# A four-layer network on one core: routed experts' weights by transfers, a two-pass recurrence input, and smaller edits to norms, routing and scan

## The chip, the cores and the metric

The kernel runs on one core of a Trainium2 chip. The metric is the device time of one execution in microseconds, as the median of several runs. The engines are TensorE (PE), VectorE (DVE), ScalarE (ACT), GpSimd (POOL) and SyncE (SP), which here issues nearly all transfers.

## The reference, cut to what matters

The network has four layers over 16 batches of 256 tokens with 128 features. Each layer is modulated (adaLN): a layer norm without gains, scaled and shifted per batch, feeds a token mixer, and another feeds a routed feed-forward part; both are added with a gate per batch.

```python
h = _layernorm(x, axis=-1) * (1 + ca) + sa
x = x + ga * _L1_attn_ref(h, ...)
h = _layernorm(x, axis=-1) * (1 + cb) + sb
x = x + gb * _L1_ffn_ref(h, ...)
```

The mixers are causal attention in layer 0, banded attention in layer 1, differential attention in layer 2 and a selective state-space recurrence in layer 3. The feed-forward parts are experts chosen by capacity with shared experts (0), the six best of 32 experts and one shared expert (1), the best of 8 experts (2), and a small block of its own with attention and the two best of 8 experts (3). The two that the change touches most, layers 1 and 2, are worked densely by the kernel: every expert sees every token, and a weight that is zero for the experts not chosen multiplies its hidden rows.

```python
combine = zeros((T, 32)).at[arange(T)[:, None], top_idx].add(top_w)
gate, up = split(einsum('th,eih->tei', x, gate_up_proj), 2)
y = einsum('tei,ehi->teh', silu(gate) * up, down_proj)
out = einsum('teh,te->th', y, combine) + shared_out
```

The recurrence of layer 3 has 256 inner channels and 16 states for each. Its inputs come from x by an in-projection, a causal convolution of four taps and Silu; a reduction to 64 + 16 + 16 rows gives dt (after a projection, a bias and a softplus), B and C. For each step the states are `h = clip(max(exp(-exp(A_log) * dt), e^-10) * h + dt * x * B, -10, 10)`, and C reads them out; the result is gated by Silu of z and projected.

## The kernel before

Tokens lie in the free dimension and features on the 128 partitions: `xT` and `hT` are 128 x 4096 in fp32. Most stages walk over 8 chunks of 512 columns (`CH`, `NCH`). `program` (L2865) calls the stages one after the other, and each stage is a block that all five engines enter and leave together, so that nothing of a stage starts before the one ahead has ended. Within a block each engine follows its own written order, and semaphores tie them together. The stages that the change touches are these.

- `norm_stage` (L145), ten times: n0a, n0b, n1a, n1b, n2a, n2b, n3a and n3b centred, n3c and n3d not. A first pass makes means (PE), centres (DVE), squares (ACT), variances (PE) and their logarithms (ACT). A second makes `Exp(-0.5 log)` on ACT in four pieces of 1024 (L215), multiplies on DVE in four pieces of 1024 (L240), and scales and shifts on DVE in 16 batches of 256 (L233; L235 where there is no shift).
- `routing_stage` (L1747): r0, r1, r2 and r3, in two halves of 16 token tiles. PE makes logits (L1823), DVE takes the largest (L1899) and subtracts it (L1900) for both halves, and then works half 0 and half 1 to their weights, which are put into `wT` as rows, one per expert.
- `experts_stage` (L2669): e1 with 16 blocks of two experts each and a shared block, with gate and up; e2 with 16 blocks of half an expert each, without up and with biases; sh0 with shared blocks only. For each chunk and block PE makes gate (L2749), up (L2752) and down (L2761), ACT the function (L2792, L2790), DVE gate times up (L2833) and POOL (for e2 POOL and DVE in turn, L2804, L2849) multiplies by the weight of the block's experts. That weight has to stand on all 128 partitions. The rows of `wT` are loaded as `w_rows` (L2719), cut by `cut` on DVE into three bf16 parts that add up to fp32 (L2815 to L2822), spread by a PE matmul with a matrix of ones `pick` (L2746) and copied by ACT (L2785).
- `ssm_inputs_stage` (L1199), ssm_in: per chunk PE projects x and z, ACT copies x (L1337) and gates z by Silu (L1345), DVE convolves, ACT takes Silu (L1352), PE reduces (L1291), multiplies B by token (L1297) and projects dt (L1304); ACT makes |d| and relu (L1369, L1370), Exp (L1374) and Ln (L1380) with DVE's passes of the softplus between them; dt times x is turned by PE (L1314), copied (L1388) and stored in `tok_rows`. All of a chunk is worked before the chunk after next.
- `ssm_scan_stage` (L1448): 256 steps, which are put into 32 windows of eight. A step works eight batches, two groups at a time: PE turns the decays (L1529) and feeds dt x B (L1517, once for two steps), DVE multiplies (L1642), adds (L1648) and clips (L1653), PE reads out by `c_blk` (L1543). ACT makes decays by 32 Exp a window (L1585). All `tok_rows` are loaded ahead (L1500), in eight transfers into one tile; DVE makes `c_blk` (L1633) once and a block diagonal of B for each window (L1625).
- `ssm_outputs_stage` (L1660): per chunk DVE adds the skip (L1715) and gates (L1722), PE projects (L1704), DVE adds to `xT` (L2883); inputs have two buffers, the results of DVE one.

Of the kernel before, what the change touches and what calls it, by code (L numbers as in the profile page):

```python
# [6 lines left out]
ALU = mybir.AluOpType  # L7
# [7 lines left out]
P = 128  # L15
NBATCH = 16
SEQ = 256
# [127 lines left out]
def norm_stage(nc, name, src, dst, ones_over_d, scale_of, shift_of, centred=True, eps=LN_EPS):  # L145

    with ExitStack() as ctx:  # L149
        st = Stage(nc, ctx, name)  # L150
        PIECES = 4
        sq = [st.sb(f"sq{i}", [P, CH]) for i in range(2)]
        rstd = st.sb("rstd", [P, TOK])
        mean_ps = [st.ps(f"mean{i}", [P, CH]) for i in range(2)]
        var_ps = [st.ps(f"var{i}", [P, CH]) for i in range(2)]
        eps_col = st.sb("eps", [P, 1])
        eps_set, mean_done, centred_done, squared, var_done, logged, inverted, scaled, shifted = (
            st.sem(n) for n in ("eps_set", "mean_done", "centred_done", "squared", "var_done", "logged",
                                "inverted", "scaled", "shifted"))
        block = ctx.enter_context(nc.Block())  # L160

        def chunk(a, c):
            return a[:, bass.ds(c * CH, CH)]

        def chunks(eng, step):
            step(0, 0)
            step(1, 1)
            with eng.Fori(1, NCH // 2) as i:
                step(2 * i, 0)
                step(2 * i + 1, 1)  # L170

        def later(c, n):
            return not isinstance(c, int) or c >= n

        @block.tensor
        def _(pe):
            def variance(c, par):
                pe.wait_ge(squared, after(c, 1, 1))
                if later(c, 2):
                    pe.wait_ge(logged, after(c, 1, -1))  # L180
                pe.matmul(var_ps[par][:, :], ones_over_d[:, :], sq[par][:, :], start=True, stop=True).then_inc(var_done, 1)

            def step(c, par):
                if centred:
                    if later(c, 2):
                        pe.wait_ge(centred_done, after(c, 1, -1))
                    pe.matmul(mean_ps[par][:, :], ones_over_d[:, :], chunk(src, c), start=True, stop=True).then_inc(mean_done, 1)
                if later(c, 1):
                    variance(c - 1, 1 - par)
            chunks(pe, step)  # L190
            variance(NCH - 1, 1)

        @block.scalar
        def _(act):
            act.wait_ge(eps_set, 1)

            def log(c, par):
                act.wait_ge(var_done, after(c, 1, 1))
                act.activation(chunk(rstd, c), var_ps[par][:, :], ACT.Ln, bias=eps_col[:, 0:1]).then_inc(logged, 1)

            def step(c, par):
                if centred:
                    act.wait_ge(centred_done, after(c, 1, 1))
                if later(c, 2):
                    act.wait_ge(var_done, after(c, 1, -1))
                act.activation(sq[par][:, :], chunk(dst if centred else src, c), ACT.Square).then_inc(squared, 1)
                if later(c, 1):
                    log(c - 1, 1 - par)
            chunks(act, step)
            log(NCH - 1, 1)  # L210

            act.wait_ge(logged, NCH)
            for k in range(PIECES):
                piece = rstd[:, k * TOK // PIECES:(k + 1) * TOK // PIECES]
                act.activation(piece, piece, ACT.Exp, scale=-0.5).then_inc(inverted, 1)  # L215

        @block.vector
        def _(dve):
            dve.memset(eps_col[:, :], eps).then_inc(eps_set, 1)
            if centred:  # L220
                with dve.Fori(0, NCH // 2) as i:
                    for par in range(2):
# [14 lines left out]
            for k in range(PIECES):  # L237
# [3 lines left out]
                if k >= 1:  # L241
                    shift(k - 1)
# [956 lines left out]
def ssm_inputs_stage(nc, name, src, dt, dtx, tok_rows, c_rows, w, consts, kept):  # L1199
# [4 lines left out]
    with ExitStack() as ctx:  # L1204
# [34 lines left out]
        def _(sp):  # L1239
# [19 lines left out]
            for stored in (kept_x, kept_z, c_stored, tok_stored):  # L1259
                for i in range(2):  # L1260
                    sp.wait_ge(stored[i], 8 * NCH)
# [1919 lines left out]
```

## Time and profile before

| | us |
|---|---|
| median of three runs (lowest, highest) | 4344.78 (4341.28, 4347.35) |
| the profiled execution | 4346.16 |
| its span | 4344.2 |
| PE busy | 3361.2 (77%) |
| DVE busy | 2182.9 (50%) |
| ACT busy | 1684.9 (39%) |
| POOL busy | 792.8 (18%) |

The mean granted clock of PE is 0.874 of full speed. The span is the time from the first to the last event in the trace of that execution; 2 us lie around it. The shares are means over stages with different limits.

### The profile page before, as it was taken

The page shows a single profiled execution, that of the slowest core. Times are in us where ns is not written, and L with a number is a line of the kernel's source. Part 1 is how long each engine was busy: PE and PEld are TensorE (multiplying, and loading weights), DVE is VectorE, ACT ScalarE, POOL GpSimd, SP SyncE. Part 2 cuts the span into 40 slices and gives each one's busy share as a digit, 9 for nine tenths or more (in the row PEclk, how much of TensorE's full clock was granted, in tenths as well). Part 3 has the DMA queues.
Part 4 walks back from the last instruction along what each step waited for, and adds up shares of the span by engine and source line. Part 5 has one row for each costly group of instructions (what it writes and reads, how often), then busy time and mean ns, then how long its engine had stood idle before and what let it go on. Part 6 is the DMA issues. An engine that isn't in the chain of part 4 may idle for free. (4 is left out here: it accounts for less than half of the span.)

```text
span 4344.2 us, 85004 instructions
## 1 busy us (share of the span) xinstructions
PE 3361.2 (77%) x32673; PEld 1889.1 (43%) x32673; DVE 2182.9 (50%) x4698; ACT 1684.9 (39%) x3292; POOL 792.8 (18%) x800
## 2 busy tenths in 40 slices
PE   4999368768996699949999977987288885499844
PEld 2555245424553344425555533433155552255433
DVE  2665552234444333336555633235299995356452
ACT  2444112122333344414343444547477771334400
POOL 1110017611100244322211202320000000111003
PEclk7999679977987899969999988997599997799957
DMA  2221034202220100022222201002500002122013
GB/s 74 64 57 35 7 109 98 38 29 67 58 56 2 49 0 0 0 46 44 46 47 42 37 1 37 0 5 84 82 1 1 2 1 79 50 64 57 23 48 106
DMA packets 226358, 178.77 MB, mean 41 GB/s; under 512 B 94994, under 2 KB 201244, under 8 KB 221564
## 3 DMA queue, kind: packets, MB, share of 16 engines
q1 hardware_dynamic: 212884, 163.40, 15.0%
q0 software_dynamic: 13120, 10.27, 1.6%
q8 instruction: 268, 4.39, 0.4%
q14 instruction: 86, 0.70, 0.0%
HBM read 111.28 MB, written 59.15 MB: 39 GB/s over the span
## 5 line engine op out<-in xcount | busy, mean ns | idle before, releaser
L601 ACT ACTIVATE att_prob<-att_slot 128x768 f32<-128x768 f32 (+1 forms) x384 | 283.9, 740 | 458.2 <-PE att_slot L494 316.2
L707 DVE TENSOR_REDUCE att_neg<-att_slot 128x6 f32<-128x768 f32 (+1 forms) x384 | 329.7, 862 | 238.6 <-PE att_slot L469 147.0
L1179 DVE TENSOR_REDUCE att_neg<-att_slot 128x6 f32<-128x768 f32 x256 | 244.8, 956 | 226.0 <-PE att_slot L975 222.3
L1100 ACT ACTIVATE att_prob<-att_slot 128x768 f32<-128x768 f32 x256 | 207.6, 811 | 329.2 <-PE att_slot L989 329.1
L2749 PE MATMUL e_g_ps<-main_hT,e_gate_w 128*128 (+1 forms) x528 | 271.3, 597 | 0.0
L2761 PE MATMUL e_out_ps<-e_hid,e_down_w 128*128 128x512 f32 x528 | 266.3, 594 | 0.0
L2785 ACT ACTIVATE e_weight<-e_wb_ps 128x512 f32<-128x512 f32 x192 | 114.6, 597 | 255.5 <-PE e_wb_ps L2746 235.1
L2804 POOL TENSOR_TENSOR e_hid<-e_mid,e_weight 128x512 f32<-128x512 f32 x128 | 162.3, 1268 | 282.0 <-PE e_out_ps L2761 136.6
L2833 DVE TENSOR_TENSOR e_mid<-e_act,e_u_ps 128x512 f32<-128x512 f32 x128 | 87.4, 687 | 225.4 <-PE e_u_ps L2752 209.3
L1642 DVE SCALAR_TENSOR_TENSOR ssm_kept<-ssm_decay_ps,ssm_states 128x256 f32<-128x256 f32 x512 | 189.3, 406 | 8.2 <-PE ssm_decay_ps L1529 7.7
L1648 DVE TENSOR_TENSOR ssm_moved<-ssm_kept,ssm_feed_ps 128x256 f32<-128x256 f32 x512 | 187.5, 403 | 1.4 <-PE ssm_feed_ps L1517 1.2
L452 PE MATMUL att_slot<-att_mask_t,att_ident_b 128*128 128x256 bf16 x768 | 149.9, 277 | 45.4 <-DVE att_neg L707 39.0
L374 POOL MEMSET att_v_pad<- 128x1280 f32 (+1 forms) x6 | 8.9, 1520 | 880.3 <-POOLq L149 880.3
L1585 ACT ACTIVATE main_hT<-dt,ssm_a_neg 128x128 f32<-128x128 f32 x512 | 165.4, 495 | 0.6 <-DVE ssm_a_neg L1629 0.6
L1585 ACT ACTIVATE ssm_decay<-dt,ssm_a_neg 128x128 f32<-128x128 f32 x512 | 165.5, 496 | 0.0
L452 PE MATMUL att_slot<-att_mask_s,att_ident_b 128*128 128x256 bf16 x768 | 154.7, 284 | 3.9 <-DMA att_kst<-stack_rows 2.6
L510 PE MATMUL att_o_ps<-att_prob,att_v_pad 128*32 128x64 f32 (+2 forms) x4096 | 155.9, 284 | 0.3
L2761 PEld LDWEIGHTS e_out_ps<-e_hid,e_down_w 128*128 128x128 f32 x528 | 98.8, 189 | 129.7 <-issue 111.5
L519 PE MATMUL att_o_ps<-att_prob,att_ones 128*32 128x256 f32 (+1 forms) x2560 | 154.2, 350 | 0.0
L1529 PE MATMUL ssm_decay_ps<-main_ident,main_hT 128*128 128x128 f32 x512 | 87.3, 296 | 85.8 <-ACT main_hT L1585 60.2
L1517 PE MATMUL ssm_feed_ps<-ssm_tok,ssm_b_blk 32*128 32x256 f32 x1024 | 149.0, 409 | 0.2
L2749 PEld LDWEIGHTS e_g_ps<-main_hT,e_gate_w 128*128 128x128 f32 x528 | 101.4, 193 | 103.9 <-issue 88.0
(480 smaller groups left out, 7158.8 us busy)
## 6 DMA issues: line engine op xcount, KB each, us to landing
stack_rows<-att_parts SPq DMA_DIRECT2D x192, 96.0 KB, 2.3
att_qst<-stack_rows SPq DMA_DIRECT2D x96, 96.0 KB
att_kst<-stack_rows SPq DMA_DIRECT2D x96, 96.0 KB
att_qst<-stack_rows SPq DMA_DIRECT2D x96, 64.0 KB
att_kst<-stack_rows SPq DMA_DIRECT2D x96, 64.0 KB
e_gate_w<-in_m_gate_w SPq DMA_DIRECT2D x6, 1024.0 KB, 4.9
e_down_w<-in_m_down_w SPq DMA_DIRECT2D x6, 1024.0 KB, 9.2
diff_q<-att_parts SPq DMA_DIRECT2D x64, 96.0 KB, 2.1
```

The costliest lines, as they stand in the source:

```text
L452: pe.matmul(out, ident_b[:, :], mask[:, :], start=True, stop=False)
L510: mm = pe.matmul(o_ps[rows, 0, cols], v[:, t, i, own], pr, start=(j == 0 and t == 0), stop=(j == 3 and t == VT - 1))
L601: act.activation(prob[(k // 2) % 2][:, 2 * (k % 2):2 * (k % 2) + 2, :], x[:, :, 0:SW], ACT.Exp, scale=SCALE).then_inc(sem("exped"), 1)
L707: dve.tensor_reduce(neg[:, 2 * k:2 * k + 2, :], x, AX.X, ALU.max, negate=True).then_inc(sem("maxed"), 1)
L1100: act.activation(prob[(k // 2) % 2][:, 2 * (k % 2):2 * (k % 2) + 2, :], slot_of("t", k)[:, :, 0:SW], ACT.Exp, scale=SCALE).then_inc(sem("e ...
L1179: dve.tensor_reduce(neg[:, :, k, :], x, AX.X, ALU.max, negate=True).then_inc(sem("maxed"), 1)
L1585: e = act.activation(out, of, ACT.Exp, scale=a_neg[:, hf, n:n + 1])
L1642: dve.scalar_tensor_tensor(out=kept[:, g, :], in0=decay_ps[t % 2][:, g, :], scalar=DECAY_MIN, in1=states[:, (t - 1) % W, g, :], op0=ALU.ma ...
L1648: dve.tensor_tensor(moved[:, g, :], kept[:, g, :], feed_ps[t % 4][:, g, :], ALU.add).then_inc(sem("add_done"), 1)
L2749: pe.matmul(g_ps[i % 2][:, :], gate_w[:, i, :], x, start=True, stop=True).then_inc(sem("gate_done"), 1)
L2761: pe.matmul(out_ps[:, :], down_w[:, i, :], hid[i % RING][:, :], start=(i == 0 and not bias), stop=(i == NB - 1)).then_inc(sem("down_done"), 1)
L2804: pool.tensor_tensor(hid[i % RING][:, :], mid[i % RING][:, :], weight[blocks[i] % 2][:, :], ALU.mult).then_inc(sem("weighed"), 1)
```

## The change

It joins edits in six functions.

- Norms: all loops are written out. The second pass makes Exp in eight chunks of 512; DVE multiplies by the norm and the scale in one instruction a batch, and ACT adds the shift by Identity with a bias, where there is one.
- Routing: a half's largest logit and its subtraction come right ahead of that half's work. r1 and r2 issue the weight loads of the experts' stage that follows (`Fetched`).
- Experts: the rows of `wT` are stored in DRAM once (`spread_rows`) and read back by SP, one broadcast over 64 (e1) or 128 partitions (e2) for each chunk and expert, into a ring of four tiles that POOL and DVE multiply by. The pick matmul, its copy on ACT and the cut are gone.
- ssm_in: a first pass over all chunks goes as far as dt before the softplus, which is kept in `dt`; x is kept in `y`. A second pass makes the softplus, with Exp and Ln by four chunks each, and the token rows. B comes out of the reduction as further rows and is transposed by PE. `a_exp`, `a_neg` and the first window's 32 decays move here from the head of the scan.
- Scan: the token rows are read in eight groups of four windows into two tiles, the third and later groups when `fed` frees a tile; the block diagonals of B and `c_blk` are made by POOL.
- ssm_out: written out, three buffers of inputs, two of DVE's results; chunk c is gated ahead of adding chunk c - 1.

The core of the diff:

```diff
 norm_stage
+            for c in range(NCH + 1):
+                if c < NCH:
+                    act.activation(chunk(rstd, c), chunk(rstd, c), ACT.Exp, scale=-0.5).then_inc(inverted, 1)
+                if centred and c >= 1:
+                    shift(c - 1)
...
+            def scale(c):
+                dve.wait_ge(inverted, c + 1)
+                for k in range(PER):
+                    n = PER * c + k
+                    dve.scalar_tensor_tensor(out=batch(dst, n), in0=batch(dst if centred else src, n), scalar=scale_of(n),
+                                             in1=batch(rstd, n), op0=ALU.mult, op1=ALU.mult).then_inc(scaled, 1)
 routing_stage
+            if fetch is not None:
+                fetch.start(sp)
...
-            shift(0)
             for i in range(HALVES):
-                if i == 0:
-                    dve.wait_ge(sem("shifted"), 1)
-                    shift(1)
+                shift(i)
                 dve.wait_ge(sem("exped"), i + 1)
 experts_stage
+                sp.dma_start(spread[:, :], wT[0:experts, :]).then_inc(sem("stored"), 16)
...
+                sp.wait_ge(sem("stored"), 16)
+                for c in range(NCH):
+                    for k in range(picks):
+                        n = picks * c + k
+                        if n >= WRING:
+                            before = n - WRING
+                            sp.wait_ge(sem("weighed"), NB * (before // picks) + last_of[before % picks] + 1)
+                        for j in range(OF):
+                            rows = slice(j * P // OF, (j + 1) * P // OF)
+                            sp.dma_start(weight[k % WRING][rows, :],
+                                         spread[OF * k + j:OF * k + j + 1, c * CH:(c + 1) * CH].to_broadcast([P // OF, CH])
+                                         ).then_inc(spread_in[k % WRING], 16)
...
-                        pe.matmul(wb_ps[:, :], pick[:, blocks[i], :], w_parts[:, bass.ds(c * CH, CH)],
-                                  start=True, stop=True).then_inc(sem("spread"), 1)
...
-                        act.activation(weight[k % 2][:, :], wb_ps[:, :], ACT.Copy).then_inc(sem("weight_copied"), 1)
 ssm_inputs_stage, ACT
+            for c in range(FOUR):
+                exponential(c)
+            for c in range(FOUR):
+                log(c)
+            for c in range(FOUR):
+                exponential(FOUR + c)
+                by_token(c)
+            for c in range(FOUR, NCH):
+                log(c)
+            for c in range(FOUR, NCH):
+                by_token(c)
+            act.activation(a_exp[:, :, :], a_log[:, :, :], ACT.Exp).then_inc(sem("a_done"), 1)
+            act.wait_ge(sem("a_ready"), 1)
+            act.wait_ge(sem("summed"), 2 * NCH)
+            step_decays(act, decay[0], dt, a_neg, 0, range(HF * NS)).then_inc(sem("expd"), 1)
 ssm_inputs_stage, DVE
             for c in range(NCH):
-                if c + 1 < NCH:
-                    convolve(c + 1)
-                softplus(c)
+                convolve(c)
+            for c in range(FOUR):
+                loosen(c)
+            for i in range(2):
+                dve.wait_ge(kept_x[i], 8 * NCH)
+            for c in range(FOUR):
+                softplus(c)
...
 ssm_scan_stage
+            def rows(j):
+                if j >= 2:
+                    sp.wait_ge(sem("fed"), 4 * SOME * (j - 1))
+                of = tok_rows[:, :].rearrange("(b v h p) f -> h p b v f", b=NBATCH, h=2, p=4)
+                for p in range(4):
+                    for h in range(2):
+                        sp.dma_start(tok[j % 2][32 * p + 16 * h:32 * p + 16 * h + 16, :, :],
+                                     of[h, p][:, SOME * j:SOME * (j + 1), :]).then_inc(tok_in[j % 2], 16)
...
+        @block.gpsimd
+        def _(pool):
+            def b_diagonal(v):
+                if v >= 2:
+                    pool.wait_ge(sem("fed"), 4 * (v - 1))
+                if v % SOME == 0:
+                    pool.wait_ge(tok_in[v // SOME % 2], IN_SOME * (v // SOME // 2 + 1))
...
+            b_diagonal(0)
+            pool.wait_ge(sem("c_loaded"), 16 * (1 + GR))
+            pool.tensor_tensor(c_blk[:, :, :], c_of, diag_c[:, :].unsqueeze(1).to_broadcast([P, GR * SEQ, B8]),
+                               ALU.mult).then_inc(sem("c_ready"), 1)
+            for v in range(1, NWIN):
+                b_diagonal(v)
...
-                if tt == 3 and v + 1 < NWIN:
-                    b_diagonal(v + 1)
 ssm_outputs_stage
+            for c in range(NCH):
+                gate(c)
+                if c >= 1:
+                    add(c - 1)
+            add(NCH - 1)
```

## Rows read from the trace of the kernel before

**Rows 1.** Busy time by stretch: start and end, length, the engines, granted clock, DMA share, GB/s.

```profile
core 0: us, PE busy (x) PEld busy (x) DVE busy (x) ACT busy (x) POOL busy (x), PEclk, DMA share, GB/s
1429.00:1453.00 24.00, 0.00 (x0) 0.00 (x0) 2.50 (x5) 0.36 (x1) 0.00 (x0) 0.50 0.76 222
1453.00:1836.00 383.00, 381.46 (x946) 168.36 (x947) 123.79 (x188) 158.19 (x265) 162.27 (x128) 0.99 0.00 0
2617.00:2638.00 21.00, 0.00 (x0) 0.00 (x0) 2.31 (x5) 0.26 (x1) 0.00 (x0) 0.53 0.70 188
2638.00:2889.00 251.00, 246.33 (x592) 104.81 (x592) 75.02 (x116) 125.85 (x193) 82.19 (x64) 0.99 0.00 0
2919.00:3087.00 168.00, 106.87 (x320) 51.80 (x320) 88.86 (x104) 109.58 (x168) 1.86 (x2) 0.74 0.23 81
3087.00:3144.00 57.00, 0.16 (x1) 0.19 (x2) 6.07 (x5) 11.36 (x36) 0.00 (x0) 0.50 0.81 88
3616.00:3682.00 66.00, 29.46 (x33) 9.37 (x34) 27.36 (x49) 0.00 (x0) 0.00 (x0) 0.62 0.38 129
```

**Rows 2.** Timeline of n0a: start, duration, engine, line, operation, tiles, idle before.

```profile
52.25 2.36 DVE L240 TENSOR_TENSOR main_hT<-main_hT,n0a_rstd 128x1024 f32<-128x1024 f32 x2 [5.13 <-ACT n0a_rstd L215]
...
59.38 2.67 DVE L233 TENSOR_SCALAR main_hT<-main_hT,main_mod 128x256 f32<-128x256 f32 x8
```

**Rows 3.** Timeline of DVE in r1.

```profile
1399.20 0.69 DVE L1899 TENSOR_REDUCE r_top<-r_l_ps 128x16 f32<-128x512 f32 x1 [5.38 <-PE r_l_ps L1823]
```

**Rows 4.** Timeline of SP's queue in cap0.

```profile
490.40 0.42 SPq L1980 DMA_DIRECT2D spare<-wT  x1
494.36 0.33 SPq L1982 DMA_DIRECT2D cap_val<-spare  x1
```

**Rows 5.** Timeline of PE at the head of e1.

```profile
1461.22 1.02 PE L2761 MATMUL e_out_ps<-e_hid,e_down_w 128*128 128x512 f32 x2
```

**Rows 6.** Timeline in the body of e1.

```profile
1601.17 0.38 PE L2746 MATMUL e_wb_ps<-e_w_parts,e_pick 96*128 x1
...
1601.39 1.02 PE L2749 MATMUL e_g_ps<-main_hT,e_gate_w 128*128 x2
```

**Rows 7.** Timeline of ACT in one chunk of ssm_in.

```profile
2967.97 1.15 ACT L1352 ACTIVATE ssm_in_x_in<-ssm_in_conv 128x512 f32<-128x512 f32 x2
...
2974.68 0.69 ACT L1369 ACTIVATE ssm_in_absolute<-ssm_in_x_ps,ssm_in_cols 128x512 f32<-128x512 f32 x1 [0.89 <-PE ssm_in_x_ps L1304]
...
2977.12 1.28 ACT L1374 ACT_TABLE_LOAD   x1
```

**Rows 8.** Timeline at the head of the scan.

```profile
3090.79 18.97 SPq L1500 DMA_DIRECT2D ssm_tok<-tok_rows  x8
...
3133.34 0.69 DVE L1625 TENSOR_TENSOR ssm_b_blk<-ssm_diag_b,ssm_tok 128x512 f32<-128x512 f32 x1 [52.05 <-DMA ssm_tok<-tok_rows]
...
3134.16 9.54 ACT L1585 ACTIVATE main_hT<-dt,ssm_a_neg 128x128 f32<-128x128 f32 x32 [0.59 <-DVE ssm_a_neg L1629]
...
3147.65 0.49 DVE L1653 TENSOR_SCALAR ssm_states<-ssm_moved 128x256 f32<-128x256 f32 x2
```

**Rows 9.** Lines L1625 and L2819: duration ns minimum, median, maximum, first and last start.

```profile
L1625 DVE TENSOR_TENSOR ssm_b_blk<-ssm_diag_b,ssm_tok x32: 671/673/691, 3133.3 to 3590.1; 128x512 f32<-128x512 f32 x32
...
L2819 DVE TENSOR_SCALAR e_w_mid<-e_w_rest x16: 422/423/1374, 1451.5 to 2832.0; 96x512 bf16<-96x512 f32 x16
```

**Rows 10.** Timeline in the first chunk of e2.

```profile
2644.12 1.02 PE L2761 MATMUL e_out_ps<-e_hid,e_down_w 128*128 128x512 f32 x2
...
2644.23 1.75 POOL L2804 TENSOR_TENSOR e_hid<-e_act,e_weight 128x512 f32<-128x512 f32 x1 [1.26 <-ACT e_act L2790]
...
2644.89 1.37 DVE L2819 TENSOR_SCALAR e_w_mid<-e_w_rest 96x512 bf16<-96x512 f32 x1
```

**Rows 11.** Timeline in the body of the scan.

```profile
3304.19 0.48 DVE L1653 TENSOR_SCALAR ssm_states<-ssm_moved 128x256 f32<-128x256 f32 x2
...
3304.31 1.13 PE L1517 MATMUL ssm_feed_ps<-ssm_tok,ssm_b_blk 32*128 32x256 f32 x8
...
3305.92 0.27 DVE L1653 TENSOR_SCALAR ssm_states<-ssm_moved 128x256 f32<-128x256 f32 x1
```

More of the change, by code:

```diff
@@ L160, in norm_stage, with batch @@
         block = ctx.enter_context(nc.Block())
         def chunk(a, c):
[L163 to L173, printed above, removed]
+            return a[:, c * CH:(c + 1) * CH]
+        def batch(a, n):
+            return a[:, n * SEQ:(n + 1) * SEQ]
@@ L193, in _ @@
+            for c in range(NCH + 1):
+                if centred and c < NCH:
+                    mean(c)
+                if c >= 1:
+                    variance(c - 1)
         @block.scalar
         def _(act):
-            act.wait_ge(eps_set, 1)
[L197 to L208, printed above, removed]
@@ L209, in _, with square @@
-            chunks(act, step)
-            log(NCH - 1, 1)
-            act.wait_ge(logged, NCH)
-            for k in range(PIECES):
-                piece = rstd[:, k * TOK // PIECES:(k + 1) * TOK // PIECES]
-                act.activation(piece, piece, ACT.Exp, scale=-0.5).then_inc(inverted, 1)
+            def square(c):
+                if centred:
+                    act.wait_ge(centred_done, c + 1)
+                if c >= 2:
+                    act.wait_ge(var_done, c - 1)
+                act.activation(sq[c % 2][:, :], chunk(dst if centred else src, c), ACT.Square).then_inc(squared, 1)
@@ new lines, in shift, with log @@
+            def shift(c):
+                for n in range(PER * c, PER * c + PER):
+                    act.wait_ge(scaled, n + 1)
+                    act.activation(batch(dst, n), batch(dst, n), ACT.Identity, bias=shift_of(n)).then_inc(shifted, 1)
+            def log(c):
+                act.wait_ge(var_done, c + 1)
+                act.activation(chunk(rstd, c), var_ps[c % 2][:, :], ACT.Ln, bias=eps_col[:, 0:1]).then_inc(logged, 1)
+            act.wait_ge(eps_set, 1)
+            for c in range(NCH + 1):
+                if c < NCH:
+                    square(c)
+                if c >= 1:
+                    log(c - 1)
@@ L2854, in step @@
                 done.then_inc(sem("updated"), 1)
-            if picks:
-                dve.wait_ge(sem("w_loaded"), 16 * len(loads))
-                cut(0)
             step(0)
```

582 lines of the change are left out of this document (273 added, 309 removed).

## The prediction

> **What bounds the kernel now.** The program is a row of stages, and each ends only when all engines have ended, so time is gained stage by stage. The view of stretches comes first [rows 1]: the dense experts e1 keep PE busy for 381 of 383 us at a clock of 0.99; in the 21 us before e2's matmuls PE does nothing while transfers run; ssm_in fills no engine (ACT 110, PE 107, DVE 89 of 168 us); for 57 us the scan only waits for transfers; in ssm_out PE's 29.5 and DVE's 27.4 us add up to nearly the whole 66, so they alternate. Then the timelines of these places: what starts first and what it waited for.
>
> **Norms (ten stages).** In n0a's second pass DVE is last: it starts at 52.25 and ends at 59.38 + 2.67 = 62.05 [rows 2], with 1024-wide multiplications at some 1.15 us and the shift pieces at 0.33. The centred ones now give the shift to ACT: 8 Exp of 512 at some 0.5 (a Silu pair of that size takes 1.15 [rows 7]) and 16 Identity with a bias. No row has one 256 wide; the nearest is 512 wide with a bias at 0.69 [rows 7], so between half of that, 0.34, and all of it. At 0.34 ACT needs 9.5 us from some 51.5 on and ends near 61: -0.9; at 0.69 it ends 5 us later. The first pass, unrolled, may lose 0.4 of loop overhead. The two non-centred norms shed four multiplications of about 1.2 and make 16 fused passes of 0.34 (5.5 us) where by the same rows 4.7 + 16 x 0.33 = 10 stood, somewhat less as their pieces do one operation and not two: -3.8. Sum 8 x -1.3 + 2 x -3.8 = **-18** (-5 to -32; 8 x 4.6 - 7.6 = +29 if a biased Identity costs 0.69).
>
> **Routing.** In r1 DVE idles 5.4 us for the second half's logits before it goes on with half 0 [rows 3]. Half 0's 12 us now begin first; of the 5.4 some 1.4 goes to the second half's two passes, which then lie between. -4.0, the same for r2 and r3, 1 for r0, which picks nothing: **-13** (-5 to -17). The new weight loads go out on SP behind r1's own and meet no other transfer.
>
> **e1.** The stage starts at 1429 [rows 1], its first down matmul at 1461.2 [rows 5]: some 32 us, of which the loads and the cutting of the weights are all but the last 5. Now the weights are there, and what remains is a store of rows and the first broadcasts. A store of rows and the load that waits for it lie 3.96 us apart in cap0 [rows 4]; with one such transfer more, POOL's 1.27 (162.3 over 128 [rows 1]) and the matmuls about 9.4: **-22.5**. In the body the pick matmul takes 1601.39 - 1601.17 = 0.22 of PE's order in each of 128 blocks [rows 6], and PE is the bound: 128 x 0.215 = **-27.5**. PE's other two or three matmuls, ACT and POOL stay; POOL's 162 us hide under PE. The cut leaves DVE, which was not last. Added are 256 broadcasts issued by SP; at some 0.45 us each (the cap0 stores stand 0.42 in the queue [rows 4]) they fill a third of the stage, and SP has nothing else. What hides them is a ring of four; without that cover see the first rival. Behind each wait on SP (for `weighed`, four blocks back) only later broadcasts queue, and POOL's multiplications wait for those. Sum **-50** (-35 to -55).
>
> **e2.** First down matmul at 2644.1 [rows 10] against a start of 2617 [rows 1]: 27, now 9.4: -17.5; 64 pick matmuls x 0.215: -13.7. **-31** (-20 to -36).
>
> **ssm_in.** 168 us now: each chunk passes three table loads of 1.28 [rows 7] and a chain ACT-PE-ACT-DVE-ACT with idle gaps. The first pass keeps the chain from x's Silu to the first pass over dt, 2974.68 - 2967.97 = 6.7 [rows 7], then two Identity (1.2) and 0.7 to go round: 8.65 a chunk. 14 us to the first chunk, 7 x 8.65, and 6 behind the last: 80. The second pass is DVE's: five 1024-wide passes a chunk at 1.15 [rows 2], 8 x 5.73 = 46, and 4.5 until its first. Behind it the token rows, a_exp, the 32 decays of 9.54 [rows 8] and the end: 15. 145 instead of 168: **-23**. A new wait stands on DVE ahead of the first softplus, for all stores of x; they were issued through the whole first pass, the last some 6 us before, and 512 KB at the 222 GB/s of e1's loads [rows 1] take 2.4. Bounds: -35; if PE stays at 1.2 GHz in the first pass, as it does at the head of the scan (0.50 [rows 1]), every chunk gets 4 to 6 us longer and the gain becomes +27.
>
> **Scan, head.** The stage starts at 3087 [rows 1], the token rows have landed at 3133.34, 42.5 us after SP began its 18.97 us of issues, and the first clip runs at 3147.65 [rows 8], 60.5 us in. Now a first group of an eighth lands at a bit over an eighth of 42.5, 5.3 + 2 of issue, S+7.5; POOL makes the first B diagonal (128x512, so 1.27 as in e1), the feed follows, and then c_blk, 4096 columns, by 8 x 1.27 = 10.2 us, from S+9 to S+19. It overlaps the first clip. **-41**: the first clip ends near S+19.4 (-30 if the issues do not shrink with their bytes, -50 if POOL does not disturb DVE).
>
> **Scan, body.** 31 B diagonals of 0.67, about 0.60 of DVE's order [rows 9], leave DVE, which is the bound: -18.6. On POOL they take 1.27 each. In e2 a DVE TENSOR_SCALAR from SBUF to SBUF of 0.42 took 1.37 when POOL's multiplication ran beside it [rows 9, 10]. The clip is such an instruction. The POOL work starts when the old window's last feed ends: 3304.31 + 1.13 and 0.13 of handing on, 1.38 after the clip at 3304.19; the next comes at 3305.92, 1.73 after that one [rows 11], so POOL would hold it for 1.27 - 0.35 = 0.92. 30 x 0.92 = +27.6. I take this, nearer to a row than a free POOL: **+9** (-18.6 to +20, if the whole 1.27 is lost). The Trainium skill's "SBUF — State Buffer", section "Who interferes with whom", says that DVE and GpSimd share one port pair by an exclusive lock, which speaks against this move; e2's row agrees. By that rule the sum stays +9, without it -18.6. The group reads of the token rows wait on SP for `fed` of a group two back; behind a wait stand only later reads, and a group of four windows lasts 55 us (32 steps of 1.73), so they are hidden; uncovered, each of seven costs 7.5 us. On POOL the next B diagonal waits for the same event, a window ahead of its first feed.
>
> **ssm_out.** 29.5 of PE and 27.4 of DVE [rows 1] now overlap with the three deep loads: 29.5 + 9 of start and end, **-27** (-20 to -32).
>
> **Sum**: -18 -13 -50 -31 -23 -41 +9 -27 = -194. The profiled execution took 4346.2 us (span 4344.2), 1.4 above the median of 4344.8: 4346.2 - 194 - 1.4 = 4151.
>
> **The rivals.**
> (a) The other side: the broadcasts do not keep pace. PE leaves (381 - 27.5)/128 = 2.76 us for a fill of 256 KB in e1 and (246 - 13.8)/64 = 3.63 in e2 [rows 1]. No row reads one DRAM row 64 or 128 times. The nearest rows are the weight loads, 222 GB/s, or 1.2 us a fill, and the token gather with its small pieces, 88 GB/s, 3.0 us [rows 1]. At 88 it costs 30 us in e1. It decides from 128 (f - 2.76) + 64 (f - 3.63) = 194, that is f = 4.06 us or 65 GB/s: above that the kernel is slower than before; at f = 5, 4151 + 287 + 88 = 4526. The large pieces of 2 KB speak against it.
> (b) POOL does not hold the clip: 4151 - 27.6 = 4123. For it: the POOL work falls 30 times only and could start a little later than I place it; against it [rows 9, 10].
> (c) ssm_in's first pass at 1.2 GHz: 4151 + 50 = 4201. For it: PE's gaps grow with fewer matmuls a chunk, and 0.74 [rows 1] shows that the clock already falls; against it: the chunk is half as long.
> (d) ACT loads a table for each change between Exp and the biased Identity in the norms: 15 loads of 1.28 in 8 norms, +154, so 4305. Against it: the Abs at 2974.68 follows Silu and Copy with no load between [rows 7]. The Trainium skill's "ScalarE: Activation LUTs", section "Table sets: the hidden batching unit", has identity and abs in every set; by that nothing is added, and the Abs agrees.
>
> **How the numbers follow.** Forecast 0.66, (a) 0.07, (b) 0.14, (c) 0.09, (d) 0.04. A time within 0.2% (9 us, what a measurement here can tell) of before needs a fill of almost exactly 4 us: 0.01. Slower is the part of (a) above it: 0.05. Faster: 0.94. The bounds of the terms, taken together and not all at one end, give some 50 us either way: 4095 to 4215 holds the forecast, (b) and (c), without (a) and (d), 0.11, and some 0.08 of larger misses.
>
> **What would show it.** e1 from start to end near 356 us, no PE gap between its blocks, first down matmul 9 to 10 us in; spread rows landed before POOL asks. Norms' ACT without table loads between Exp and Identity. ssm_in with some 4 table loads and an 8 to 9 us beat. In the scan, first clip 19 us in; 30 clips of about 1.2 us beside POOL's multiplications; 1.73 us else. ssm_out near 38 us. The forecast is wrong if POOL waits for broadcasts, if PE's clock is near 0.5 in ssm_in's first pass, or if the scan's head still waits for SP.

## The result and the profile after

The changed kernel takes 4152.93 us (median of four runs, 4150.19 to 4157.09) against 4346.07 us before in the same comparison: a ratio of 0.9548, 95% interval 0.9535 to 0.9560. Forecast were 4151. The profiled execution took 4152.5 us with a span of 4150.3.

The lengths of the stages in the two profiled executions, from the start of each stage's first instruction to that of the next, put beside the terms of the sum:

| part | forecast, us | measured, us |
|---|---|---|
| ten norms | -18 | -14.1 |
| routing r0, r1, r2, r3 | -13 | -1.7, -3.8, -0.9, -4.8: -11.1 |
| e1 (405.6 to 357.9) | -50 | -47.6 |
| e2 (271.5 to 243.4) | -31 | -28.1 |
| ssm_in (168.3 to 144.2) | -23 | -24.1 |
| scan (528.7 to 481.7), until the first clip pair has ended | -41 | -43.3 |
| scan, after that | +9 | -3.7 |
| ssm_out (65.5 to 35.9) | -27 | -29.6 |
| all other stages | 0 | +7.8 |
| span | -194 | -193.9 |

So the sum is nearer than its terms: four of them were 2 to 4 us too large, three 1 to 3 us too small, the scan's body was put 13 us too high, and the stages that the change leaves alone are 8 us longer in this trace than in the one of before, which turns out to be scatter (before_once_more, below).

The view of stretches of the kernel after, with the columns of [rows 1]: the two passes of ssm_in, the head of the scan and its body, ssm_out, e1's body and e2's body.

```profile
core 0: us, PE busy (x) PEld busy (x) DVE busy (x) ACT busy (x) POOL busy (x), PEclk, DMA share, GB/s
2838.30:2919.16 80.86, 68.53 (x160) 25.89 (x160) 44.12 (x64) 44.66 (x82) 1.86 (x2) 0.90 0.32 113
2919.16:2982.40 63.24, 15.74 (x64) 12.54 (x64) 43.94 (x41) 50.37 (x86) 0.00 (x0) 0.50 0.20 71
2982.45:3000.90 18.45, 7.79 (x31) 5.13 (x32) 10.17 (x13) 8.38 (x28) 9.41 (x3) 0.50 0.36 90
3000.90:3464.10 463.20, 397.91 (x3299) 244.14 (x3297) 457.31 (x1527) 350.14 (x1156) 32.30 (x30) 0.98 0.03 9
3464.10:3500.00 35.90, 17.29 (x33) 5.95 (x33) 27.02 (x40) 0.00 (x0) 0.00 (x0) 0.84 0.70 237
1453.00:1786.60 333.60, 332.20 (x775) 146.73 (x773) 95.91 (x145) 76.42 (x128) 153.15 (x121) 1.00 0.32 93
2589.00:2809.20 220.20, 215.44 (x494) 91.46 (x492) 48.52 (x76) 81.78 (x119) 75.25 (x60) 1.00 0.21 68
```

PE still fills e1 (332.2 of 333.6 us) and nearly fills e2 (215.4 of 220.2), now with transfers beside it (93 and 68 GB/s) where [rows 1] had none. The first pass of ssm_in ran at a clock of 0.90, so rival (c) did not come; the second went at 0.50, where PE is not last. In ssm_out the time is 35.9 us with PE busy 17.3 and DVE 27.0: they overlap, and DVE is the longer one.

The head of e1, timeline of all engines, beside the 32 us of [rows 5]:

```profile
1428.67 0.33 SPq L2772 DMA_DIRECT2D spread_rows<-wT  x1
...
1433.33 12.64 SPq L2785 DMA_DIRECT2D e_weight<-spread_rows  x16
...
1437.13 1.26 POOL L2859 TENSOR_TENSOR e_hid<-e_mid,e_weight 128x512 f32<-128x512 f32 x1 [47.73 <-DMA e_weight<-spread_rows]
...
1438.45 2.08 PE L2825 MATMUL e_out_ps<-e_hid,e_in_down_w 128*128 128x512 f32 x2 [4.34 <-POOL e_hid L2859]
```

The store goes out at 1428.67, the broadcasts from 1433.33 on, POOL's first product at 1437.13, and the first down matmul at 1438.45: 9.8 us in, 9.4 were forecast. The 47.73 is POOL's idle time back into the stage ahead; behind this first product POOL's waits in e1 end with a broadcast twice only, 0.7 us in all. In e2 the first down matmul starts 10.5 us in, behind a matmul with the biases at 8.7.

n0a's second pass, answering to [rows 2]:

```profile
50.90 1.15 ACT L215 ACTIVATE n0a_rstd<-n0a_rstd 128x512 f32<-128x512 f32 x2
51.66 1.67 DVE L231 SCALAR_TENSOR_TENSOR main_hT<-main_hT,main_mod,n0a_rstd 128x256 f32<-128x256 f32 x4 [4.63 <-ACT n0a_rstd L215]
52.18 0.91 ACT L200 ACTIVATE main_hT<-main_hT,main_mod 128x256 f32<-128x256 f32 x2
...
60.09 1.69 ACT L200 ACTIVATE main_hT<-main_hT,main_mod 128x256 f32<-128x256 f32 x4
```

No table load lies between Exp and the biased Identity, so rival (d) did not come. Two Identity of 256 columns take 0.91 and four 1.69, which is 0.42 to 0.46 each, between the bounds of 0.34 and 0.69; ACT ends at 61.78 and not at 61.

ACT and PE in ssm_in's first pass, two chunks in a row, and the first table load of the second pass:

```profile
2869.42 1.96 PE L1306 MATMUL ssm_in_red_ps<-y,ssm_in_w_red 128*96 128x512 f32 x4
...
2878.02 1.96 PE L1306 MATMUL ssm_in_red_ps<-y,ssm_in_w_red 128*96 128x512 f32 x4
...
2920.23 1.28 ACT L1391 ACT_TABLE_LOAD   x1
```

The beat is 2878.02 - 2869.42 = 8.60 us; the forecast had 8.65. ACT loads a table six times in the stage in place of 24.

The head and the body of the scan, answering to [rows 8] and [rows 11]:

```profile
2982.45 3.81 SPq L1539 DMA_DIRECT2D ssm_tok<-tok_rows  x8
...
2989.11 1.07 POOL L1665 TENSOR_TENSOR ssm_b_blk<-ssm_diag_b,ssm_tok 128x512 f32<-128x512 f32 x1 [148.87 <-DMA ssm_diag_b<-in_s_diag_b]
...
2991.16 7.26 POOL L1671 TENSOR_TENSOR ssm_c_blk<-ssm_c_in,ssm_diag_c 128x4096 f32<-128x4096 f32 x1 [0.98 <-DMA ssm_c_in<-c_rows]
...
2993.11 6.54 DVE L1698 TENSOR_SCALAR ssm_states<-ssm_moved 128x256 f32<-128x256 f32 x2
```

```profile
3221.74 0.49 DVE L1698 TENSOR_SCALAR ssm_states<-ssm_moved 128x256 f32<-128x256 f32 x2
...
3223.11 1.08 POOL L1665 TENSOR_TENSOR ssm_b_blk<-ssm_diag_b,ssm_tok 128x512 f32<-128x512 f32 x1 [13.37 <-PE ssm_feed_ps L1568]
3223.47 1.06 DVE L1698 TENSOR_SCALAR ssm_states<-ssm_moved 128x256 f32<-128x256 f32 x2
...
3224.45 0.74 DVE L1687 SCALAR_TENSOR_TENSOR ssm_kept<-ssm_decay_ps,ssm_states 128x256 f32<-128x256 f32 x2
```

The second half of the first pair, from a narrower timeline:

```profile
2998.37 1.13 POOL L1665 TENSOR_TENSOR ssm_b_blk<-ssm_diag_b,ssm_tok 128x512 f32<-128x512 f32 x1
2998.49 1.16 DVE L1698 TENSOR_SCALAR ssm_states<-ssm_moved 128x256 f32<-128x256 f32 x1
```

A clip takes two instructions, one for each group, and the rows show them as a pair. POOL begins to make c_blk at 2991.16 and ends at 2998.42; the clip pair that started at 2993.11 lasts 6.54 us, where [rows 8] have 0.49. Its first instruction takes 5.46 and ends at 2998.57, 0.15 behind c_blk. POOL goes straight on to the second B diagonal, until 2999.49, and the pair's second instruction, which takes 1.16, ends 0.15 behind that. In the body, alone, one such instruction takes 0.28. The text calls such a lengthening a hold. In the body the B diagonal starts on POOL at 3223.11, that is 1.37 us after the clip at 3221.74, as forecast; it ends at 3224.19, and the clip pair beside it takes 1.06 in place of 0.48.

### The profile page after: what moved, and what is told of

It is laid out like the page before. It is cut to its first block and busy times, and to the rows that moved or that the text cites. A ratio compares the mean times of both kernels' runs of the same rounds, so it can differ in the third digit from the quotient of the medians.

```text
span 4150.3 us, 83231 instructions
## 1 busy us (share of the span) xinstructions
PE 3282.0 (79%) x32385; PEld 1856.2 (45%) x32385; DVE 2101.0 (51%) x4537; ACT 1601.8 (39%) x3233; POOL 832.6 (20%) x833
## 5 line engine op out<-in xcount | busy, mean ns | idle before, releaser
L2813 PE MATMUL e_g_ps<-main_hT,e_in_gate_w 128*128 (+1 forms) x528 | 269.3, 595 | 3.4 <-PEq L1794 2.2
L2825 PE MATMUL e_out_ps<-e_hid,e_in_down_w 128*128 128x512 f32 x528 | 267.3, 597 | 4.3 <-POOL e_hid L2859 4.3
L2847 ACT ACTIVATE e_act<-e_g_ps 128x512 f32<-128x512 f32 x136 | 81.1, 597 | 270.1 <-PE e_g_ps L2813 270.1
L1206 ACT ACTIVATE main_hT<-dt,a_neg 128x128 f32<-128x128 f32 x512 | 165.9, 496 | 0.5 <-PEq L1217 0.5
L1206 ACT ACTIVATE decay<-dt,a_neg 128x128 f32<-128x128 f32 x512 | 165.7, 496 | 0.3 <-DVE a_neg L1485 0.3
L2825 PEld LDWEIGHTS e_out_ps<-e_hid,e_in_down_w 128*128 128x128 f32 x528 | 100.0, 191 | 133.2 <-issue 114.9
L2813 PEld LDWEIGHTS e_g_ps<-main_hT,e_in_gate_w 128*128 128x128 f32 x528 | 99.9, 191 | 132.9 <-issue 125.3
L450 PE MATMUL att_slot<-att_mask_s,att_ident_b 128*128 128x256 bf16 x768 | 156.4, 287 | 3.6 <-DMA att_kst<-stack_rows 2.3
L960 PE MATMUL att_slot<-att_mask_s,att_ident_b 128*128 128x256 bf16 x512 | 105.0, 289 | 54.2 <-POOL att_qst L906 24.4
L1698 DVE TENSOR_SCALAR ssm_states<-ssm_moved 128x256 f32<-128x256 f32 x512 | 146.5, 325 | 0.1
```

The lines of the kernel that those rows point to most:

```text
L450: pe.matmul(out, ident_b[:, :], mask[:, :], start=True, stop=False)
L1206: made = act.activation(to, of, ACT.Exp, scale=a_neg[:, hf, n:n + 1])
L2813: pe.matmul(g_ps[i % 2][:, :], gate_w[:, i, :], x, start=True, stop=True).then_inc(sem("gate_done"), 1)
L2825: pe.matmul(out_ps[:, :], down_w[:, i, :], hid[i % RING][:, :], start=(i == 0 and not bias), stop=(i == NB - 1)).then_inc(sem("down_done"), 1)
```

## The experiments

Each starts from the kernel after and is compared with the kernel before on the same chip. The lengths of single stages come from the profiled execution of each, beside those of the kernel after; in the seven experiments that leave the scan as it is, it takes 481.1 to 481.6 us against 481.7. The terms for routing, ssm_out and the reading of token rows in groups were not tested by a run of their own.

**pool_behind_clip.** One wait is added to POOL: each B diagonal from the third on also waits until a clip has ended (`stepped` counts clips).

```diff
                 if v >= 2:
                     pool.wait_ge(sem("fed"), 4 * (v - 1))
+                    pool.wait_ge(sem("stepped"), GR * (W * v - 11))
```

> The B diagonals stay on POOL, but each from the third on also waits for the clip of the next step, so that it starts right behind a clip and not 1.38 us after it began. Theory (POOL's multiplication holds the clip, a DVE instruction from SBUF to SBUF): POOL starts about 0.6 us after the clip began, its 1.08 us end at 1.7, just ahead of the next clip at 1.73; the 30 clip pairs of 1.06 to 1.10 us fall back to 0.48, and the kernel gains 30 x 0.57 = 17 us (4136). Rival (the long clips have another cause, or the multiply and the add beside it are held as well): 0 or slower, with long multiplies or adds in their place.

Measured: 4133.66 us, a ratio of 0.949 (0.9474 to 0.9506). The scan takes 464.6 us in place of 481.7, -17.1; the other stages scatter. The timeline of the body, where a B diagonal falls:

```profile
3199.15 0.49 DVE L1699 TENSOR_SCALAR ssm_states<-ssm_moved 128x256 f32<-128x256 f32 x2
...
3199.56 0.75 DVE L1688 SCALAR_TENSOR_TENSOR ssm_kept<-ssm_decay_ps,ssm_states 128x256 f32<-128x256 f32 x2
3199.78 1.08 POOL L1666 TENSOR_TENSOR ssm_b_blk<-ssm_diag_b,ssm_tok 128x512 f32<-128x512 f32 x1 [12.74 <-issue]
3200.22 0.75 DVE L1694 TENSOR_TENSOR ssm_moved<-ssm_kept,ssm_feed_ps 128x256 f32<-128x256 f32 x2
...
3200.88 0.49 DVE L1699 TENSOR_SCALAR ssm_states<-ssm_moved 128x256 f32<-128x256 f32 x2
```

POOL starts 0.63 us after the clip began, ends at 3200.86, and the next clip begins at 3200.88, 1.73 behind the last; the pairs take 0.49, and the multiply and the add beside POOL 0.75 as elsewhere. Of the 30 held pairs of the body one is left, at 3005.60. The hold is shown: the same work on POOL, only placed beside the multiply and the add (each has one operand in PSUM), costs nothing.

**b_diagonal_on_dve.** The loop over `b_diagonal(v)` goes from POOL to DVE, behind the fourth clip of a window.

```diff
-            for v in range(1, NWIN):
-                b_diagonal(v)
...
+                if tt == 3 and v + 1 < NWIN:
...
+                    b_diagonal(v + 1)
```

> The 31 B diagonals behind the first go back to DVE, behind the fourth clip of a window as in the kernel before; all else stays. Theory (the move to POOL was worth little as it turned 0.60 of DVE's order into 0.57 of a held clip): +18.6 - 17 = +1.5 us, within 5 us of 4153. Rival (POOL's work costs DVE nothing in the body): +18.6 us, 4171.

Measured: 4155.06 us, 0.9536 (0.9520 to 0.9552); the scan takes 483.4 us, +1.7. The rival is out: this part of the change bought next to nothing by itself. With pool_behind_clip, in the same comparison, it is worth 483.4 - 464.6 = 18.8 us, which is 0.61 for each of 31 diagonals; the prediction took 0.60 for DVE's order.

**c_in_pieces.** pool_behind_clip, and c_blk in eight multiplications of 32 steps each, `c_piece(0)` ahead of the first clip, the others behind one clip each.

```diff
...
+            c_piece(0)
+            for t in range(NWIN // 2):
+                pool.wait_ge(sem("stepped"), GR * (t + 1))
+                if t == 0:
+                    b_diagonal(1)
+                elif t in (4, 12):
+                    b_diagonal(2 + t // 8)
+                elif t < 10 and t - (t > 4) < 8:
+                    c_piece(t - (t > 4))
...
```

> As pool_behind_clip, and c_blk is made in eight pieces of 32 steps, the first ahead of the first clip and the others each behind a clip. Theory: besides the 17 us, the first clip pair (6.54 us beside the c_blk of 7.26) falls to 0.5, so -6 more: 4130. Rival (a piece costs so much more that POOL is late with the next B diagonal or with the first read-out): no gain over pool_behind_clip, or a wait of PE for POOL at the first read-out.

Measured: 4132.90 us, 0.9474 (0.9457 to 0.9490). The scan takes 461.1 us, 3.5 less than in pool_behind_clip, where 6 were expected. The timeline of its first steps:

```profile
2997.34 0.49 DVE L1713 TENSOR_SCALAR ssm_states<-ssm_moved 128x256 f32<-128x256 f32 x2
...
2999.64 1.07 POOL L1676 TENSOR_TENSOR ssm_c_blk<-ssm_c_in,ssm_diag_c 128x512 f32<-128x512 f32 x1 [0.65 <-DVE ssm_states L1713]
3000.77 0.76 DVE L1702 SCALAR_TENSOR_TENSOR ssm_kept<-ssm_decay_ps,ssm_states 128x256 f32<-128x256 f32 x2 [1.21 <-PE ssm_decay_ps L1580]
...
3002.10 0.49 DVE L1713 TENSOR_SCALAR ssm_states<-ssm_moved 128x256 f32<-128x256 f32 x2
```

The first pairs take 0.49. The two held pairs that pool_behind_clip had left, one at the head and one in the body, cost it 6.3 us; here one diagonal still holds a clip, behind 3007.74, for 0.85, so 5.5 us of holding are gone. But DVE's multiply now waits four times in the first 27 us for PE's turned decays, first 1.21 us at 3000.77 and 2.4 in all, where pool_behind_clip waits once for 0.5. That leaves the 3.5. PE's granted clock is 0.50 in the first 18 us. This and pool_behind_clip have the lowest ratios, 0.9474 and 0.949 against 0.9548 for the changed kernel; between them the difference is within the scatter of whole executions.

**weights_not_ahead.** `fetch=` and `fetched=` are left out for e1 and e2.

```diff
-            routing_stage(nc, "r1", hT, 32, weights("m1_"), consts, wT, "top6", fetch=e1_in)
+            routing_stage(nc, "r1", hT, 32, weights("m1_"), consts, wT, "top6")
...
```

> The weights of e1 and e2 are loaded by their own stages again, behind the store of the rows, and not from the routing stages. Theory (two things shortened the head of e1, the fetch and the missing cut): 3.3 MB at 222 GB/s are 15 us in e1 and 2.1 MB some 10 in e2, so the first down matmul moves from 9.8 us to about 18 to 20 and from 8.7 to about 13 to 15: +13 to +17 us in all, the routing stages the same within 0.5. Rival (store, broadcasts and POOL hide the loads): 0 to +4. Rival (the early loads slow the routing stages): r1 and r2 get shorter by over 1 us.

Measured: 4170.30 us, 0.9575 (0.9559 to 0.9590). e1 becomes 10.5 us longer and e2 6.8: 17.3, just above the theory's 13 to 17. The head of e1:

```profile
1425.86 0.33 SPq L2772 DMA_DIRECT2D spread_rows<-wT  x1
1426.24 0.41 SPq L2728 DMA_DIRECT2D e_in_gate_w<-in_m_gate_w  x1
...
1440.04 2.07 PE L2813 MATMUL e_g_ps<-main_hT,e_in_gate_w 128*128 128x512 f32 x2 [15.23 <-DMA e_in_down_w<-in_m_down_w]
```

PE starts only when all weights have landed, 14.2 us in, and the first down matmul follows at 21.8, later than the expected 18 to 20. Before, it stood 31.4 us behind the stage's start, in the kernel after 9.8. Of these 21.7 us of e1's head the fetch is worth 10.5, as e1's length shows; the rest falls to the missing cut and its loads of rows, which no run takes apart. r2 is 2.5 us shorter here, which looked like the second rival, but it is also 29.7 to 29.8 in three other runs that do fetch ahead, and r1 stays at 42.7: the rival is not borne out.

**broadcasts_four_times, broadcasts_twice, copies_of_distinct_rows.** Each fill of the ring carries more transfers, and POOL and DVE wait for all of them.

```diff
+                            for to in (weight, *unread):
-                            sp.dma_start(weight[k % WRING][rows, :],
+                                sp.dma_start(to[k % WRING][rows, :],
...
+                                             other[rows, c * CH:(c + 1) * CH] if to is not weight else
                                              spread[OF * k + j:OF * k + j + 1, c * CH:(c + 1) * CH].to_broadcast([P // OF, CH])
```

`unread` is one tile ring in broadcasts_twice and three in the others; the line with `other` (the input `xT`) is in copies_of_distinct_rows alone.

> Each broadcast of the experts' weights is issued four times, the second to fourth into tiles that nothing reads, and POOL and DVE wait for all four. Theory (the broadcasts are hidden, with a wide margin): 256 KB keep the DMA engines busy 0.33 of the 2.74 us that a fill has in e1, so four take 3.6 us of transfer, or 8 issues of about 0.5 = 4 us of SP: e1 gets 128 x 0.9 to 1.3 = 110 to 170 us longer; e2 has 3.4 us a fill and four issues, so 0 to +40. In all +110 to +210: 4263 to 4363. From it a single fill costs 0.9 to 1.0 us, far from the 4.06 from which it would have decided. Rival (a): the single broadcast is near its limit, so four of them need four times 2.5 us or more: e1 alone over +900 us.

> Each broadcast is issued twice, the second into tiles that nothing reads. In broadcasts_four_times the DMA engines moved 161 GB/s at a share of 0.84 to 0.95, which is 1.63 us for a single fill of 256 KB, not the 0.9 that the share of 0.33 at 95 GB/s had suggested. Theory (that rate is the limit): two fills need 3.26 us against 2.74 in e1, so e1 gets 128 x 0.5 = 65 us longer, 423; in e2 3.26 against 3.43: 0 to +10. Rival (the rate falls only when many transfers queue up): both unchanged within 10 us.

> As broadcasts_four_times, but the three further transfers of each fill read 128 or 64 distinct rows of 2 KB of an input tensor and not one row again; destinations and sizes are the same. Theory (rereading one row of DRAM sets the 161 GB/s): one broadcast of 1.63 us and three of 1.2 us at the 222 GB/s of the weight loads are 5.2 us a fill, e1 about 690 us in place of 854. Rival (the limit lies in the transfers' number and size, not in the row): e1 stays within 20 us of 854.

Measured: broadcasts_four_times takes 4811.70 us, 1.1065 (1.1046 to 1.1083); e1 is 853.8 us (+495.9) and e2 412.6 (+169.2). Neither side was right: I had read the share of 0.33 as a linear measure. broadcasts_twice (a single run, 4227.54 us) has e1 at 433.2 (+75.2) and e2 at 246.5 (+3.1), near its theory's +65 and 0 to +10. copies_of_distinct_rows (a single run, 4469.22) has e1 at 670.5 and e2 at 246.5. The same stretch of e1 in the three, in this order, with the columns of [rows 1]:

```profile
1500.00:1780.00 280.00, 172.57 (x271) 61.83 (x270) 34.27 (x52) 27.06 (x46) 54.06 (x43) 0.77 0.84 161
```

```profile
1500.00:1780.00 280.00, 253.57 (x545) 104.06 (x544) 66.41 (x101) 53.97 (x91) 107.72 (x86) 0.96 0.87 159
```

```profile
1500.00:1780.00 280.00, 201.61 (x352) 74.78 (x351) 43.42 (x66) 34.63 (x58) 68.30 (x55) 0.83 0.71 205
```

Two and four broadcasts a fill both stop at 159 to 161 GB/s, so one fill of 256 KB costs 1.63 us of the 2.74 that e1 has; the ring's transfers have a margin of 1.1 us and not of 1.8, and twice the rows would already have cost 75 us.

The 205 GB/s of the third run is no limit of its transfers. SP, which issues all of them, has no pause there:

```profile
1600.53 0.60 SPq L2788 DMA_DIRECT2D e_weight<-spread_rows  x1
1601.17 2.03 SPq L2788 DMA_DIRECT2D e_unread<-in_xT  x3
1603.25 0.64 SPq L2788 DMA_DIRECT2D e_weight<-spread_rows  x1
1603.93 1.88 SPq L2788 DMA_DIRECT2D e_unread<-in_xT  x3
1605.85 0.60 SPq L2788 DMA_DIRECT2D e_weight<-spread_rows  x1
```

Eight issues of some 0.6 us, one right behind the other, make the 5.3 us of a fill, and a transfer lands a median of 3.2 us after its issue, hardly later than the 3.0 of the kernel after; with two or four broadcasts a fill that is 6.7 to 7.1. So e1 at 670.5 comes near the theory's 690, but because SP is full. The body of e2, where a fill has half as many transfers of twice the size, separates the two causes, broadcasts_four_times first, copies_of_distinct_rows second:

```profile
3100.00:3440.00 340.00, 239.67 (x446) 91.22 (x446) 43.52 (x68) 74.76 (x109) 69.19 (x55) 0.90 0.93 169
```

```profile
2900.00:3100.00 200.00, 196.70 (x451) 83.61 (x450) 43.75 (x69) 74.89 (x109) 69.50 (x55) 1.00 0.88 288
```

Four broadcasts stop at 169 GB/s and make e2 169.2 us longer; with three of the four transfers reading distinct rows 288 GB/s pass and e2 is only 3.2 us longer. SP's issues take 1.5 us each in the first and 0.4 in the second, so there the transfers hold SP up and not SP the transfers. With the same sizes and destinations, rereading one row is slower. The two sources are also different tensors, which these runs do not separate.

**ring_of_two.** `RING, WRING = 3, 4` becomes `3, 2`.

> The ring of weight tiles has two in place of four. Theory (the ring is what hides a broadcast's latency): a tile comes free, SP issues (about 0.5 to 1), the rows land 3.0 us later, POOL multiplies 1.27, which is 5.2 to 5.7 us for two blocks of 2.57 in e1: +0 to +35 us there; in e2 two fills have 6.9 us: 0. Rival (the latency does not matter, PE's order alone does): 0. Rival (SP's issue is slow): over +60.

Measured: 4154.64 us, 0.9547 (0.9531 to 0.9563); e1 357.5 and e2 243.6, both within 0.5 us of the kernel after. POOL does feel it: in e1 81 of its waits end with a broadcast, 151 us in all, against 3 and 48 us in the kernel after. The first of these waits, 47 and 47.7 us, goes back into the stage ahead; so some 103 us of waiting are new. But e1 is no longer for it; a depth of four was no condition of the gain.

**norms_of_before.** `norm_stage` is the function of the kernel before.

> The ten norms are those of the kernel before, all else as changed. Theory (the norms' gain is what the stages' lengths in the two traces show, 0.3 to 1.4 us for a centred one and 3.2 to 3.7 for the others): +14 us, 4167. Rival (the prediction's term): +18. Rival (they give nothing of their own): 0.

Measured: 4169.33 us, 0.9579 (0.9563 to 0.9595). The ten norm stages are 12 us longer than in the kernel after: 0.2 to 1.1 each for the eight centred ones (6.4), 2.6 and 3.2 for the others. That is nearer to the theory's 14 than to the prediction's 18.

**tables_each_chunk.** The second pass of ssm_in takes Exp of chunk c + 1 and Ln of chunk c in turn.

```diff
-            for c in range(FOUR):
-                exponential(c)
-            for c in range(FOUR):
-                log(c)
...
+            exponential(0)
+            for c in range(NCH):
+                if c + 1 < NCH:
+                    exponential(c + 1)
+                if c >= 2:
+                    by_token(c - 2)
+                log(c)
```

> ssm_in's second pass works chunk by chunk, with Exp of the next chunk ahead of Ln of this one, so that each of the 8 chunks loads both tables; the first pass is as changed. Theory (DVE is last in the second pass at 5.7 us a chunk, and batching keeps ACT under it): ACT then needs 3 passes of 1.04, two loads of 1.28 and 1.45 of copies, 7.1 us and the handing on: +11 to +20 us. Rival (the first pass gives all of the gain, the loads are hidden): 0 to +3 us.

Measured: 4156.34 us, 0.9548 (0.9530 to 0.9567); ssm_in takes 151.6 us, +7.4, between the two expectations; in the other nine experiments that share its code it takes 143.2 to 146.3. ACT in its two passes:

```profile
2838.80:2919.70 80.90, 69.11 (x160) 26.11 (x160) 44.12 (x64) 43.95 (x80) 1.86 (x2) 0.88 0.32 113
2919.70:2990.40 70.70, 16.10 (x65) 12.55 (x64) 44.30 (x41) 63.55 (x97) 0.00 (x0) 0.50 0.18 63
```

ACT is busy 63.6 of 70.7 us there against 50.4 of 63.2 in the kernel after, 13.2 more, of which 7.4 reach the end: part of the loads did hide under DVE. Of ssm_in's 24.1 us the batching by four thus gives some 7; the other 17 are left for the work in two passes and the smaller edits of the stage, which no run takes apart.

**before_once_more.** The kernel before, unchanged.

> The kernel before, unchanged, for a second trace. The stage of the routed experts e0, which the change leaves alone, took 235.5 us in its first trace and 239.3 to 243.2 in the traces of the changed kernel and its variants; the banded attention took 386.4 against 386.3 to 393.9. Theory (scatter of unchanged stages from one execution to the next): e0 within 236 to 243. Rival (the change moves something that slows e0): 235.5 within 1.

Measured: a single run, 4359.96 us. The banded attention takes 395.7 us against 386.4, with the same code; over all runs it goes from 386.3 to 395.7, so its +2.9 in the kernel after is scatter. For e0 the expectation compares unlike things: its 239.3 to 243.2 for the changed kernel and its variants run to sh0's first instruction within `experts_stage`, but there the loads of sh0's weights are issued from `Fetched`, 3.1 us earlier. Counted to these loads, e0 takes 235.5 and 236.7 us in the two traces of before, 238.6 in the kernel after and 236.2 to 240.1 in its variants. The sets overlap, and no effect of the change on e0 is shown. All the stages that the change leaves alone add up to 2467.5 and 2484.2 us in the two traces of before, and to 2467.3 to 2481.6 in the eleven others, the 2475.4 of the kernel after among them. So the +7.8 of the table is within the scatter of the same code.

## Why the forecast came out, and where its steps did not

- **Norms**: the mechanism was right, the term was too large by 4 us. The Identity took some 0.43 and not 0.34, and the 16 fused passes of n3c 6.42 us and not 5.5.
- **Routing**: right for r1, r3 and r0 (-3.8, -4.8, -1.7). r2 was taken at r1's price, but its half's work is 4 us and not 12, so DVE still waits for the second half's logits of PE, 2.0 us in this trace: -0.9. With the same code r2 goes from 29.7 to 32.6 us over the eleven traces, against 33.5 and 33.2 before, so this is the low end of its gain.
- **e1**: the first down matmul comes 9.8 us in instead of 9.4 and so 21.7 us earlier, where 22.5 was the term; the body without the pick matmuls gives the other 25.9, for 27.5. PE leaves no gap. That the broadcasts would be covered was right, but the reason given, a ring of four, was not needed: the ring can be halved. Rival (a)'s price for a fill, 1.2 to 3.0 us by its nearest rows, is 1.63, against the 2.76 that it would have to pass.
- **e2**: -28.1 for -31. The first down matmul comes 15.9 us earlier (26.4 to 10.5), not 17.5: the prediction counted the 26.4 as 27, from a rounded start, and its 9.4 left out the matmul with the biases that stands ahead. The rest, 12.2, was put at 13.7.
- **ssm_in**: -24.1 for -23; the beat of 8.60 was forecast at 8.65. Of the two causes named for the old length the tables weighed the lesser part (some 7); the rest is put down to the chain through the engines, which is argued and not tested.
- **Scan, head**: -43.3 for -41. c_blk took 7.26 us on POOL and not 10.2, and it held the clip until its end, as forecast; the second diagonal behind it, which the sum left out, held the pair's second half for 0.9 more.
- **Scan, body**: this step missed. The sum had +9 and the trace has -3.7. The hold is there, 30 times, at the place given, but it is 0.57 us long and not 0.92, which is 30 x 0.35 = 10 of the 13 us. Of the 0.35, 0.19 is POOL's multiplication, which takes 1.08 us here, where one operand repeats a column, while the 1.27 was read from one whose operands are both full rows. Most of the rest is that the sum let the whole clip run behind POOL's end, whereas a held clip instruction ends some 0.15 behind it and an unheld one takes 0.28. Some 2 us are left; DVE's waits for PE in the body fell from 2.2 to 0.7 us, which the sum did not have. DVE's 0.61 for 0.60 changes nothing. Rival (b), no hold at all, was wrong by 17 us. The Trainium skill's "SBUF — State Buffer", section "Who interferes with whom", says that VectorE contends with GpSimd in the modes in which it uses both port pairs, which `tensor_scalar` (the clip) can enter, that whoever issues first has the shared pair for the whole instruction, and that outside these modes a VectorE instruction with at most one SBUF input does not contend. The trace agrees in both, with the 5.46 us of the clip that ends with c_blk and the 0.75 of the multiply and the add beside POOL in pool_behind_clip.
- **ssm_out**: -29.6 for -27. PE had been taken for the longer engine, with the 29.5 us that it took at a clock of 0.62; it went at 0.84, took 17.3, and DVE set the pace. In ten other traces of the same code the stage takes 36.6 to 38.2.
- **What was not in the sum**: +8 in stages left alone, all of it within their scatter, which is 17 us between the two traces of before. The stages that the change touches give -202 in this trace where -194 was forecast. That the total came out within 2 us of 4151 rests on this scatter, the terms that were too large and the miss in the scan cancelling: to that nearness luck belongs.

## What to carry to other kernels

Work moved from VectorE to GpSimd can cost VectorE as much as it saves: here 0.57 us of hold stood against the 0.61 of each diagonal that moved. In this scan it was free beside the instructions that have an operand in PSUM; find such a place in the loop and tie GpSimd's start to it by a wait. A busy share of the DMA engines at a low rate says little of the rate at which they are full: to know the margin of a transfer that is hidden, issue it twice, and look whether the transfers or the engine that issues them are full. In a sum of many terms read each stage's own length afterwards, as errors of 10 us can cancel; and measure the scatter of untouched stages in a second trace of the same kernel, with the same boundaries, before giving it a cause.

## What the runs showed of the hardware that was not expected

- Broadcast reads of one 2 KB row of DRAM stop at 159 to 161 GB/s with 64 partitions a transfer (e1, DMA share 0.84 to 0.87) and at 169 with 128 (e2, 0.93); where three of four transfers read distinct rows, e2 has 288 GB/s at 0.88 and PE keeps its pace. A single broadcast stream ran at 93 GB/s with a share of 0.32.
- SP's issue of a transfer over 64 partitions took some 0.6 us in copies_of_distinct_rows; eight of them a fill set the length of e1 there, at 205 GB/s and a DMA share of 0.71.
- GpSimd's multiplication of 128x512 takes 1.27 us with two full operands and 1.07 to 1.08 us where one or both repeat a column; 4096 columns in one instruction take 7.26 us, 0.91 for 512.
- A clip on VectorE that meets a multiplication on GpSimd ends 0.15 us behind that whole multiplication: behind c_blk after 5.46 us, behind a B diagonal after 0.85 to 1.16, where it takes 0.28 alone.
